# One tensor between the mixers and the projection, or one for each mixer

## What was changed

`cat` becomes two tensors, `local` and `spectral`, of 32 channels each. The stores of the mixers go to whole rows of their own tensor; the load of a half in `project` has three parts (`local`, `spectral`, `x`) and its event counts 48 where it counted 32. GpSimd's copy reads the two parts of 32 channels and writes them into the same places of `src` as before.

```diff
@@ project
-            raw = [[p.sbuf(f"raw{k}{i}", [P, WQ, C]) for k in range(2)] for i in range(2)]
+            raw = [[p.sbuf(f"mixed{i}", [P, 2, WQ, HALF]), p.sbuf(f"raw{i}", [P, WQ, C])] for i in range(2)]
...
-            loaded = [Event(p.sem(f"loaded{i}"), 32) for i in range(2)]
+            loaded = [Event(p.sem(f"loaded{i}"), 48) for i in range(2)]
...
-                copy(src[half][:, :, k, :], raw[half][k][:]).then_inc(beside[k].sem, 1)
+                if k == 0:
+                    copy(src[half][:, :, 0, :].rearrange("p w (s c) -> p s w c", s=2), raw[half][0][:]).then_inc(beside[0].sem, 1)
+                else:
+                    copy(src[half][:, :, 1, :], raw[half][1][:]).then_inc(beside[1].sem, 1)
...
-                            for k, t in enumerate((cat, x)):
-                                sp.dma_start(raw[half][k][:],
+                            for to, t in ((raw[half][0][:, 0], local), (raw[half][0][:, 1], spectral), (raw[half][1][:], x)):
+                                sp.dma_start(to,
                                              t[bass.ds(i // STRIPS, 1), half * P:(half + 1) * P, bass.ds((i % STRIPS) * WQ, WQ)]
                                              .rearrange("a p w c -> (a p) w c")).then_inc(loaded[half].sem, 16)
@@ local_mixer
-                        rows = cat[bass.ds(T // SLABS, 1), bass.ds((T % SLABS) * 16 + s * 8, 8), :, 0:HALF] if not isinstance(T, int) \
+                        rows = local[bass.ds(T // SLABS, 1), bass.ds((T % SLABS) * 16 + s * 8, 8)] if not isinstance(T, int) \
...
@@ global_mixer
-                        sp.dma_start(cat[bass.ds(b, 1), hh * P:(hh + 1) * P, :, HALF:C].rearrange("a p w c -> (a p) w c"),
+                        sp.dma_start(spectral[bass.ds(b, 1), hh * P:(hh + 1) * P].rearrange("a p w c -> (a p) w c"),
                                      xs[:, bass.ds(buf, 1), hh].rearrange("p a w c -> p (a w) c")).then_inc(x_stored.sem, 16)
...
@@ build
-    cat = nc.dram_tensor("cat", [B, H, W, C], F32).ap()
+    local, spectral = (nc.dram_tensor(k, [B, H, W, HALF], F32).ap() for k in ("local", "spectral"))
```

More of the change, by code:

```diff
@@ L146, in input_statistics, with project @@
                            averaging, mean, rstd, 1e-5)
-def project(nc, x, cat, y, ident_d, proj_wT, proj_b2, bv_d, averaging1, mean1, rstd1):
+def project(nc, x, local, spectral, y, ident_d, proj_wT, proj_b2, bv_d, averaging1, mean1, rstd1):
     B = x.shape[0]
@@ L552, in unit_place, with local_mixer @@
     return j // 8 + 1, j % 8 // 4, j % 4
-def local_mixer(nc, x, cat, ident_d, wq_d, wk_d, wv_d, bq_d, bk_d, pos_d, mask_d, onehot_d, avg_d, fresh_d, pick_d,
+def local_mixer(nc, x, local, ident_d, wq_d, wk_d, wv_d, bq_d, bk_d, pos_d, mask_d, onehot_d, avg_d, fresh_d, pick_d,
                 mean0, rstd0):
@@ L704, in store @@
                         sp.sem_inc(passed_sp, 1)
-                        rows = cat[bass.ds(T // SLABS, 1), bass.ds((T % SLABS) * 16 + s * 8, 8), :, 0:HALF] if not isinstance(T, int) \
-                            else cat[T // SLABS:T // SLABS + 1, (T % SLABS) * 16 + s * 8:(T % SLABS) * 16 + s * 8 + 8, :, 0:HALF]
+                        rows = local[bass.ds(T // SLABS, 1), bass.ds((T % SLABS) * 16 + s * 8, 8)] if not isinstance(T, int) \
+                            else local[T // SLABS:T // SLABS + 1, (T % SLABS) * 16 + s * 8:(T % SLABS) * 16 + s * 8 + 8]
                         for a_ in range(2):
@@ L1210, with global_mixer @@
 TWO_PI = 6.2831850
-def global_mixer(nc, x, cat, dft, params, mean0, rstd0):
+def global_mixer(nc, x, spectral, dft, params, mean0, rstd0):
     B = x.shape[0]
@@ L1697, in build @@
         input_statistics(nc, x[0:1], a["avg0"], mean0[:, 0:GROUPS], rstd0[:, 0:GROUPS])
-        local_mixer(nc, x, cat, a["ident"], a["wq"], a["wk"], a["wv"], a["bq"], a["bk"], a["pos"], a["mask"],
+        local_mixer(nc, x, local, a["ident"], a["wq"], a["wk"], a["wv"], a["bq"], a["bk"], a["pos"], a["mask"],
                     a["onehot"], a["avg8"], a["fresh"], a["pick"], mean0, rstd0)
-        global_mixer(nc, x, cat, dft, params, mean0, rstd0)
-        project(nc, x, cat, y, a["ident"], a["proj_w"], a["proj_b"], a["bv"], a["avg1"], mean1, rstd1)
+        global_mixer(nc, x, spectral, dft, params, mean0, rstd0)
+        project(nc, x, local, spectral, y, a["ident"], a["proj_w"], a["proj_b"], a["bv"], a["avg1"], mean1, rstd1)
         scan(nc, y, out, a["ident"], a["conv_w"], a["conv_b"], mean1, rstd1)
```

## What the kernel has to compute

```python
def _L0_conv_ref(x, w_qkv, b_qkv, pos_emb, amp_w, amp_b, pha_w, pha_b, proj_w, proj_b):
    ...
    b, h, w, c = x.shape                      # 8, 256, 256, 64, float32
    half = c // 2
    x1 = _local_mixer(x[..., :half], w_qkv, b_qkv, pos_emb)
    x2 = _global_mixer(x[..., half:], amp_w, amp_b, pha_w, pha_b)
    cat = jnp.concatenate([x1, x2], axis=-1)
    out = jnp.einsum('bhwc,dc->bhwd', cat, proj_w) + proj_b
    return out
...
x = x + _L0_conv_ref(_gn(x), ...)
x = x + _L1_conv_ref(_gn(x), L1_conv_w, L1_conv_b)
```

## Where the time went without the edit

| | |
|---|---|
| median of 3 executions | 9495.68 us (9491.4 to 14029.17) |
| profiled execution, time and span | 9495.36 us, 9493.5 us |
| granted TensorE clock, mean over the span | 0.987 |
| TensorE busy | 8909.9 us (94%) |
| VectorE busy | 7698.6 us (81%) |
| ScalarE busy | 6223.9 us (66%) |
| GpSimd busy | 2514.2 us (26%) |
| packets of the DMA queues | 3314736, of which 3066537 under 512 B |

### Profiler output for the unedited kernel

One profiled execution on the slowest core, in us unless ns is written; L12 is line 12 of the kernel. 1 busy time (PEld: TensorE's weight loads), 2 busy tenths in 40 slices (PEclk: granted clock), 3 DMA queues, 4 the chain that ended last, 5 costly groups with the idle time before them and its releaser, 6 DMA issues. The chain is left out here.

```text
span 9493.5 us, 234690 instructions
## 1 busy us (share of the span) xinstructions
PE 8909.9 (94%) x78204; PEld 6496.9 (68%) x78204; DVE 7698.6 (81%) x13629; ACT 6223.9 (66%) x10423; POOL 2514.2 (26%) x2188
## 2 busy tenths in 40 slices
PE   5999999999999999999688888888599998999999
PEld 4878878878878877788577777777455554555554
DVE  6888888888888888888588888888477777777777
ACT  4777777777777777777477777777466664333333
POOL 2554554555455455444100000000022220000000
PEclk9999999999999999999899999999799999999999
DMA  7556556556555565522626666662499995444444
GB/s 145 57 55 65 57 57 64 57 58 62 57 61 60 56 63 60 54 33 30 64 27 71 71 71 71 71 71 35 115 380 379 379 379 200 177 173 171 174 170 168
DMA packets 3314736, 1084.02 MB, mean 114 GB/s; under 512 B 3066537, under 2 KB 3207596, under 8 KB 3273388
## 3 DMA queue, kind: packets, MB, share of 16 engines
q1 hardware_dynamic: 3181484, 948.05, 54.1%
q10 hardware_dynamic: 133120, 134.23, 4.3%
HBM read 679.42 MB, written 402.65 MB: 114 GB/s over the span
## 5 line engine op out<-in xcount | busy, mean ns | idle before, releaser
L925 PE MATMUL attn_scores<-attn_kb,attn_qb 128*128 128x256 f32 x8192 | 2046.5, 393 | 15.1 <-DMA attn_kb<-in_pos 6.7
L765 POOL TENSOR_TENSOR attn_kb<-attn_kst,attn_mask 64x2048 f32<-64x2048 f32 x512 | 1841.1, 3596 | 562.1 <-ACT attn_kst L1021 537.5
L925 PEld LDWEIGHTS attn_scores<-attn_kb,attn_qb 128*128 128x128 f32 x8192 | 1475.6, 190 | 286.1 <-issue 17.9
L467 PE MATMUL scan_conv<-scan_u,scan_cw 128*128 128x512 f32 x3072 | 1405.6, 593 | 14.1 <-DVE scan_u L421 14.1
L1116 DVE TENSOR_TENSOR attn_ss<-attn_scores,attn_mx 128x1024 f32<-128x1024 f32 x1024 | 1253.4, 1224 | 65.6
L1113 DVE TENSOR_REDUCE attn_mx<-attn_scores 128x16 f32<-128x1024 f32 x1024 | 1242.0, 1213 | 15.1 <-PE attn_scores L925 14.7
L1038 ACT ACTIVATE attn_ss<-attn_ss 128x1024 f32<-128x1024 f32 x1024 | 1087.7, 1062 | 197.5 <-DVE attn_ss L1116 183.6
L936 PE MATMUL attn_turned<-attn_ident,attn_ss 128*128 128x128 f32 x8192 | 1063.9, 273 | 0.2 <-DVE attn_pts L1123 0.2
L192 POOL COPY proj_src<-proj_raw 128x2048 f32<-128x2048 f32 x128 | 243.8, 1904 | 3035.6 <-DMA proj_raw<-in_x 2248.6
L501 ACT ACTIVATE scan_g<-scan_conv,scan_cb 128x512 f32<-128x512 f32 x512 | 351.7, 687 | 965.9 <-PE scan_conv L467 965.9
L936 PEld LDWEIGHTS attn_turned<-attn_ident,attn_ss 128*128 128x128 f32 x8192 | 927.2, 141 | 0.8 <-DVE attn_pts L1123 0.4
(11 more groups left out here) (197 smaller groups left out, 16557.2 us busy)
## 6 DMA issues: line engine op xcount, KB each, us to landing
proj_raw<-cat SPq DMA_DIRECT2D x128, 1024.0 KB, 6.4
proj_raw<-in_x SPq DMA_DIRECT2D x128, 1024.0 KB, 8.5
y<-proj_ys ACTq DMA_DIRECT2D x128, 1024.0 KB, 6.8
scan_y<-y SPq DMA_DIRECT2D x64, 2048.0 KB, 7.7
out<-scan_out SPq DMA_DIRECT2D x256, 512.0 KB, 4.8
attn_ahead<-in_x SPq DMA_DIRECT2D x56, 2048.0 KB, 16.7
attn_xt<-in_x SPq DMA_DIRECT2D x256, 256.0 KB, 4.5
cat<-attn_lo SPq DMA_DIRECT2D x4096, 16.0 KB
```

What stands on the lines that cost most here:

```text
L467: last = nc.tensor.matmul(pc[c][:], cw[:, d, :], u[c][:, :, d:d + H2], start=(d == 0), stop=(d == 2))
L765: last = nc.gpsimd.tensor_tensor(kb[k][s][r, 8 * half:8 * half + 8], kst[half][r].unsqueeze(2).to_broadcast([64, 8, HEADS, 64]), mask[r].u ...
L925: last = nc.tensor.matmul(ps[c % 2][:, w], qb[k][s][:, q], kb[k][s][:, q].rearrange("p h t -> p (h t)"), start=True, stop=True)
```

## Expected

TensorE was taken to bound the local mixer and the projection, while at the global mixer's end it waits for the last image's store. Sum: 9496 - 40 (shorter wait) + 0 (projection) = 9456 us, between 9425 and 9500 us.

## Measured

Change in run time: -0.39%.

The changed kernel takes 9456.43 us in the median (9454.74 to 9458.23), the kernel before 9493.61 us; the ratio is 0.9961, with a 95% interval of 0.9948 to 0.9975. One execution of the kernel before, at 14029.17 us, lies far above its five others (9491.4 to 9495.68 us) and is left out of the ratio.

What follows compares the result with a forecast made beforehand.

Steps and rivals of the forecast that it cites:

- a gain of 40 us: End of the global mixer: TensorE's wait of 65.4 us ahead of the projection falls to about 25 us.
- The stores of the seven earlier images give nothing: Global mixer: these stores also shorten, but run behind TensorE's work, so they gain nothing.
- The local mixer, where nothing was expected either: Local mixer: it keeps its 128-byte pieces and TensorE fills the stage, so no change was expected.
- The last store takes 22 us at the projection's 380 GB/s, and some latency: End of the global mixer: 8.4 MB at 380 GB/s takes 22 us; with latency the wait is about 25 us.
- The constants do not stand in a queue behind the stores: Start of the projection: the prediction claimed its constants, which TensorE awaits last, queue behind the last image's stores.
- While it is stored the DMA engines move only 92 GB/s: End of the global mixer: the DMA rate claimed for storing the last image of 8.4 MB before the change.
- In pieces of 128 bytes with gaps: End of the global mixer: how the last image was stored before; its own tensor gives 32 KB runs per partition.
- The projection: 0: Projection: 4 KB runs for half the bytes, a third load issue and GpSimd's copy stay hidden behind TensorE; 0 us.
- The two buffers that the prediction gave a half: Projection: each half was said to have two buffers, so a microsecond more of loading is hidden.

## Looking back

### Why the prediction was right

The forecast was 9456 us, the measured time 9456.43 us. Such closeness is partly luck. The forecast took a gain of 40 us from 9496 us; the measured gain is 37.2 us from 9493.6 us, and the two errors nearly cancel. The stages ahead of the change also differ by some us from run to run (the global mixer's last stores were issued between 6761.1 and 6767.0 us in six profiles).

**The main cause.** The global mixer may not end before its last image of 8.4 MB has landed, and TensorE stands still for that. With both mixers in one tensor each pixel's 32 channels were a piece of 128 bytes, and the image left at 145 GB/s; in a tensor of its own a partition writes one run, and it left at 438 GB/s. TensorE's wait fell from 65.4 to 26.6 us, by 38.8 us, and the span by 38.6 us. With that one image's store cut into 128-byte pieces again, and everything else of the change kept, the kernel took 9495.85 us against 9491.98 us before.

**"The stores of the seven earlier images give nothing": right.** With the last image alone in pieces those seven were stored in long runs, and the gain was gone all the same. Between 4700 and 6700 us, where they are stored, the DMA engines' busy share fell from 0.54 to 0.42, and TensorE's busy time stayed (1725.87 and 1726.97 us). The local mixer, where nothing was expected either, ended as before: SyncE issued its successor's first load at 4664.59 us and now does at 4663.26 us.

**"The last store takes 22 us at the projection's 380 GB/s, and some latency": right in size, by terms that were off.** The rate was 438 GB/s, with no loads beside the store; 8.4 MB take 19.2 us at it. The wait was 26.6 us where 25 was forecast: 1.2 us until the stores are issued, 22.2 us until SyncE issues the projection's constants, and 3.1 us until TensorE has them. The constants do not stand in a queue behind the stores, as the prediction had it; SyncE waits for the landing first and issues them then.

**"While it is stored the DMA engines move only 92 GB/s": the number was misread.** That row averages a slice of 50 us, of which the store filled only the last 33. Inside the store the rate was 145 GB/s, at which 8.4 MB take 58 us. The sum did not use the 92, so nothing came of it.

**"In pieces of 128 bytes with gaps": the pieces count, gaps in device memory are not needed.** With the last image written as one dense run from a source in 128-byte pieces the wait was 69.0 us; whether pieces without gaps on either side are as slow was not tried. Nor was it the issuing: with the two last stores of the kernel before issued from two queues, SyncE's 29.4 us of issue fell to 0.58 us, and the wait stayed at 65.4 us.

**"The projection: 0": right within about 1 us.** Three loads for two and 4 KB runs stayed hidden behind TensorE: GpSimd's copy took 1897 ns at the median (1898 before), the DMA engines moved 379 GB/s (380 before), and TensorE was busy 200 of 200 us. Only at the start, where nothing hides them, do the three loads show: from the first matmul to the first transposition it took 9.7 and 9.8 us in the two profiles with two loads, and 10.6 to 10.9 us in the four with three. The 3.0 us by which the stage grew are no more than it varies: up to the scan's first convolution it took 1102.3 and 1106.9 us with two loads, and 1103.3 to 1105.3 us with three. The slack did shrink: behind the first transposition GpSimd's copy waited last for a load 11 times, 72.5 us in all, where it was 3 times and 19.7 us, while TensorE waited only once there, 1.0 us for ScalarE. The two buffers that the prediction gave a half are, by the kernel's code, one in which its load lands and `src` behind it.

### What to carry to other kernels

Look for the moment when a stage ends on a store with nothing behind it: there the layout of a tensor in device memory cost the full difference of its last transfer, 38.8 us here, while the same layout cost nothing for the seven images whose stores ran behind other work. Two producers that interleave short runs in one tensor can each get a tensor of their own, if the consumer has room for a load more. Read a DMA rate from a stretch that lies wholly inside the transfer.

### What the runs showed of the hardware

- A piece of a DMA cost about 10 ns of one of the 16 DMA engines beside its bytes, by an estimate from the rates: 9.4 ns at 128 bytes (145 GB/s, two stores), 10.4 ns at 128 bytes (136 GB/s, four stores), 9.8 ns at 512 bytes (287 GB/s, four stores), each against 438 GB/s for one long run a partition. The engines' busy share was 0.92 to 1.11 in these stores; whether they spend the time themselves or on what hands them the pieces no run separates. The Trainium skill (DMA: Bandwidth & Descriptors, Specifications) gives 512 B as the least transfer for line rate; here 512 bytes reached 287 of 438 GB/s, so the measurement decides against that for this store.
- Short pieces on the SBUF side alone were as slow as on both sides (137 and 136 GB/s), and on the side of device memory alone nearly so (145 GB/s).
- The time that a queue's record shows for issuing a DMA can be time in which it was held up by an earlier DMA on the same queue: 29.4 us for two stores on one queue (0.6 and 28.8 us), 0.58 and 0.73 us for the same stores on two, with the same wait of 65.4 us behind them.
